# Layers one and three of a four-layer block as one stream of score steps

### What is the reference?

```python
# one row b of layer one (layer three: biases, gates on some branches, tanh GELU, no rope,
# and the context normed as well)
h = adaln(x[b], cond[b]);   q, k, v = rope(h @ Wq), rope(h @ Wk), h @ Wv     # self-attention
x[b] += softmax(q @ k.T / 4) @ v @ Wo                                        # 16 heads, 512 x 512
h = adaln(x[b], cond[b]);   q, k, v = rope(h @ Wq2), rope(ctx[b] @ Wk2), ctx[b] @ Wv2
x[b] += softmax(q @ k.T / 4) @ v @ Wo2                                       # cross-attention
x[b] += gelu(adaln(x[b], cond[b]) @ W1 + b1) @ W2 + b2                       # 256 -> 1024 -> 256
```

### What was edited?

Layers one and three no longer loop over rows. Each becomes one unrolled stream of 128 steps, eight phases (row, attention) of 16 steps; while phase p has its steps, the keys, values and queries of phase p + 1, the output projection of phase p - 1, the norms, and half of a feed-forward (up, one GELU over all hidden units, down) are issued at fixed places between half steps on each engine. q, k and v have two buffers, `hid`, `ous`, `at_tok`, `cosb` and `xnF` buffers of their own. First scores use two banks (`F`), second scores two (`S[0]`, `S[1]`), and two banks (`X`) serve all inserted work.

```diff
+PHASES = [(0, 0), (1, 0), (0, 1), (1, 1), (2, 0), (3, 0), (2, 1), (3, 1)]
+NP = len(PHASES)
+SPAN = NT * H // G
+STEPS = NP * SPAN
+FFN_AT = {3: 0, 4: 1, 7: 2, 8: 3}
...
-        F = [A[0], A[1], T[1]]
+        F = [S[2], A[1]]
+        X = [T[1], A[0]]
...
 # ScalarE
+                def exponential(s, r):
+                    i = G * s + r
+                    if s >= 2 and r == 0:
+                        act.wait_ge(pv_done.handle, pv_done.before(L, s - 1))
+                    act.wait_ge(second_psum.handle, second_psum.before(L, i + 1))
+                    act.activation(hT[:, i % 8, :], S[i % 2][:, :], ACT.Exp, scale=QSC).then_inc(exp_ready.handle, 1)
...
+                def up_out(f, j):
+                    m1 = SCOLS[L]["m1"]
+                    act.wait_ge(hid_psum.handle, hid_psum.at(L, f, j + 1))
+                    act.activation(hid[:, j, :], X[j % 2][:, :], ACT.Identity, bias=SV[:, m1 + j:m1 + j + 1]).then_inc(hid_ready.handle, 1)
+                def gelu(f):
+                    act.wait_ge(hid_ready.handle, hid_ready.at(L, f, NH))
+                    flat = hid[:, :, :].rearrange("p j n -> p (j n)")
+                    act.activation(flat, flat, {0: ACT.Gelu, 2: ACT.Gelu_apprx_tanh}[L]).then_inc(gelu_ready.handle, 1)
...
 # TensorE
+                def first_scores(u, j):
+                    p, g, t, r = u // SPAN, u // NT % 4, u % NT, (j + 2) % G
+                    i = G * u + j
+                    if i >= 2:
+                        pe.wait_ge(max_ready.handle, max_ready.before(L, i - 1))
...
+                    mm(F[i % 2][:, :], q[rows(r), g, t * P:(t + 1) * P], k[rows(r), g, :],
+                       start=True, stop=True).then_inc(first_psum.handle, 1)
...
+                    if i >= 2:
+                        pe.wait_ge(exp_ready.handle, exp_ready.before(L, i - 1))
+                    q, k = qkT[p % 2]
+                    mm(S[i % 2][:, :], k[rows(r), g, t * P:(t + 1) * P], q[rows(r), g, :],
+                       start=True, stop=True).then_inc(second_psum.handle, 1)
...
+                def first_half(p, c):
+                    if c == 1 and p - 1 in FFN_AT:
+                        down(FFN_AT[p - 1], 0)
+                        down(FFN_AT[p - 1], 1)
...
+                    if c == 10 and p + 1 < NP and not PHASES[p + 1][1]:
+                        next_queries(p + 1)
...
+                def second_half(p, c):
+                    if c == 1 and p - 1 in FFN_AT:
+                        down(FFN_AT[p - 1], 2)
+                        down(FFN_AT[p - 1], 3)
+                    if c == 4 and p + 1 < NP:
+                        next_keys(p + 1)
+                    if c == 5 and p + 1 < NP:
+                        next_values(p + 1)
+                    if c == 7 and p >= 1:
+                        if p + 1 < NP:
+                            pe.wait_ge(v_out.handle, v_out.before(L, 2 * p + 4))
+                        attended(p - 1)
+                    if c == 8 and p >= 1:
+                        project_out(p - 1)
+                    if c == 12 and late_ln(p):
...
+                        ln_turn(ln_event(L, p, True))
+                    if c == 13:
+                        if p in FFN_AT:
+                            ln_there(ln_event(L, p, True))
+                            up(FFN_AT[p], 0)
+                            up(FFN_AT[p], 1)
+                        elif 0 < p < NP - 1:
+                            next_queries(p + 1)
...
+                for u in range(4 - SPAN, STEPS + SPAN + 2):
+                    p, c, s = u // SPAN, u % SPAN, u - AHEAD
+                    for half in range(2):
+                        for j in (2 * half, 2 * half + 1):
+                            if 0 <= s < STEPS:
+                                second_scores(s, j)
+                            if 0 <= u < STEPS:
+                                first_scores(u, j)
+                        if half == 0:
+                            if 0 <= s - 1 < STEPS:
+                                products(s - 1)
+                            if 0 < u <= STEPS and u % NT == 0:
+                                max_rows(u // NT - 1)
+                            first_half(p, c)
+                        else:
+                            if c % NT == 2 and 0 <= (u - 10) // NT < GROUPS:
+                                tokens((u - 10) // NT)
+                            second_half(p, c)
...
 # VectorE
+                def maximum(u, j):
...
+                    dve.wait_ge(first_psum.handle, first_psum.before(L, i + 1))
+                    row = ROW * r + D * (1 - gg % 2)
+                    dve.tensor_reduce(negmax[:, gg % 2, t, row:row + 1], F[i % 2][:, :], AX.X, ALU.max, negate=True).then_inc(max_ready.handle, 1)
```

More of the change, by code:

```diff
@@ L313, in att @@
             return dict(v=v, n=n, t0=t0, n0=n0, h0=h0, d0=d0, a0=a0)
[L314 to L319, removed]
+        ATT = {1: [att("one", 0)],
+               3: [att("window", 0), att("topk", 1, t0=H, h0=H, d0=H // 2, a0=H // 2)]}
         NTILES = dict(topk=64, one=4, window=H)
@@ L347, in scale_shift, with early_ln, late_ln, ln_event @@
             return modc[:, 4 * mi + half:4 * mi + half + 1], modc[:, 4 * mi + 2 + half:4 * mi + 3 + half]
+        def early_ln(L, p):
+            if p in (3, 4) or p == 0:
+                return "first"
+            return "context" if L == 2 and p in (1, 2, 5, 6) else None
+        def late_ln(p):
+            return 1 <= p <= NP
+        def ln_event(L, p, late):
+            n = 1
+            for i in range(p + 1):
+                n += early_ln(L, i) is not None
+                if i < p or late:
+                    n += late_ln(i)
+            return n
+        def shift_scale(L, b, mi, half):
+            if mi is None:
+                return None, None
+            return mod[:, b, 4 * mi + half:4 * mi + half + 1], mod[:, b, 4 * mi + 2 + half:4 * mi + 3 + half]
+        def early_target(L, p):
+            if early_ln(L, p) == "first":
+                return xnT, PHASES[p + 1][0], 0
+            return cnT, None, None
+        def late_target(L, p):
+            if p in FFN_AT:
+                return xnF[L], FFN_AT[p], 1 if L == 2 else 2
+            return xnT, PHASES[p + 1][0], None if L == 2 else 1
         def copy_probs(eng, L, b, att, j):
@@ L435, in ln, with value_bias @@
                 pool.tensor_tensor(rstd[:, 1, :], rstd[:, 0, :], mhalf[:, :], ALU.pow).then_inc(rstd_ready.handle, 1)
-            def qkv(L, b, n):
[L438 to L443, removed]
+            def value_bias(L, p):
+                bo = BCOLS[L]["qkv2" if PHASES[p][1] else "qkv"] + 2 * C
+                for pair in range(2):
+                    v = vzs[p % 2][:, 2 * pair:2 * pair + 2, :, 0:D]
+                    pool.wait_ge(v_out.handle, v_out.before(L, 2 * p + pair + 1))
+                    pool.tensor_tensor(v, v, BB[:, bo:bo + C].rearrange("p (o h d) -> p o h d", o=1, d=D).to_broadcast([P, 2, H, D]),
+                                       ALU.add).then_inc(v_ready.handle, 1)
@@ new lines, in rope_cos, with rstd_at @@
+            def rope_cos(p, raw, cos, i0):
+                for m in range(2):
+                    pool.wait_ge(raw.handle, raw.before(0, 2 * p + m + 1))
+                    pool.tensor_tensor(cosb[:, m, :], left[:, i0 + m, :], ropeT[:, 0, :], ALU.mult).then_inc(cos.handle, 1)
+            def rstd_at(L, e):
+                pool.wait_ge(stats_ready.handle, stats_ready.before(L, NT * e))
+                pool.sem_inc(passed, 1)
+                step.did(pool.tensor_scalar(rstd[:, 0, :], mv[:, :, 1], EPS[L], None, ALU.add))
+                step.wait()
+                pool.tensor_tensor(rstd[:, 1, :], rstd[:, 0, :], mhalf[:, :], ALU.pow).then_inc(rstd_ready.handle, 1)
@@ new lines, in soft_layer @@
+            def soft_layer(L):
+                pool.wait_ge(prep_read.handle, prep_read.before(L, 1 + (B if GATE[L] else 0)))
+                pool.memset(vz2, 0.0).then_inc(vz2_ready.handle, 1)
+                pool.wait_ge(vz2_ready.handle, vz2_ready.before(L, 1))
+                pool.memset(vz2[:, :, :, D:D + 1], 1.0).then_inc(vz2_ready.handle, 1)
+                pool.wait_ge(vz2_ready.handle, vz2_ready.before(L, 2))
+                for p in range(-1, NP + 1):
+                    if p >= 0 and early_ln(L, p):
+                        rstd_at(L, ln_event(L, p, False))
+                    if p + 1 < NP:
+                        if L == 0:
+                            rope_cos(p + 1, k_raw, k_cos, 0)
+                        else:
+                            value_bias(L, p + 1)
+                    if late_ln(p):
+                        rstd_at(L, ln_event(L, p, True))
+                    if p + 1 < NP and L == 0:
+                        rope_cos(p + 1, q_raw, q_cos, 2)
+                    step.reset()
@@ L571, in group_out @@
                     act.wait_ge(tok_psum.handle, tok_psum.at(L, b, H // G * att["n"] + g - 1))
[L572 to L590, removed]
```

(173 more changed lines are left out.)

595 lines of the change are left out of this document (384 added, 211 removed).

### What did one profiled run look like?

How to read it: one execution, slowest core, us unless ns; L and a number is a source line. 1 busy time by engine, 2 the same in 40 slices (tenths; PEclk the granted TensorE clock), 3 DMA queues, 4 the chain that set the end, 5 groups by cost and what they waited for, 6 DMA issues and landing times.

```text
span 4224.5 us, 47958 instructions
## 1 busy us (share of the span) xinstructions
PE 3671.5 (87%) x14912; PEld 1748.7 (41%) x14912; DVE 2091.2 (50%) x4625; ACT 1549.1 (37%) x2613; POOL 488.0 (12%) x452
## 2 busy tenths in 40 slices
PE   7888888898899997888788887888988988998898
PEld 3333343333455554334343343463345336325433
DVE  4435444455222222544445444436945964784694
ACT  3334423443211221343334333324623642562462
POOL 1000000000000000000000000002411420340241
PEclk9899899998899998989999898978997998898899
DMA  2000000000200001000000000110000000000000
GB/s 83 6 1 1 6 1 1 6 1 1 91 5 5 5 7 66 1 6 1 6 1 1 6 1 1 43 51 6 1 6 6 1 1 6 6 1 6 1 1 6
DMA packets 11494, 47.36 MB, mean 11 GB/s; under 512 B 1376, under 2 KB 5728, under 8 KB 9568
## 3 DMA queue, kind: packets, MB, share of 16 engines
q1 hardware_dynamic: 10656, 42.00, 2.6%
q0 software_dynamic: 576, 2.10, 0.1%
HBM read 42.00 MB, written 2.10 MB: 10 GB/s over the span
## 4 chain that ended last, share of the span: by engine, by line
PE 74%; DVE 10%; issue 9%; ACT 4%; POOL 1%; DMA 1%; DVEq 0%; ACTq 0%; SPq 0%; POOLq 0%; another core or an unknown queue 0%
PE S L863 12%; PE A L840 7%; PE O L875 6%; PE A L1053 5%; PE S L750 4%; PE S L927 4%; PE T L967 3%; PE T L1018 3%; PE A L1004 3%; PE T L840 2%; DVE tmp L1301 2%; PE T L1063 2%; PE S L924 2%; PE A L1011 2%; PE A L947 2%
## 5 line engine op out<-in xcount | busy, mean ns | idle before, releaser
L863 PE MATMUL S<-stk 32*128 32x512 f32 x2048 | 700.0, 665 | 49.0 <-ACT pT L585 42.0
L585 ACT ACTIVATE pT<-S 128x512 f32<-128x512 f32 x1024 | 558.9, 599 | 498.0 <-PE S L863 496.6
L840 PE MATMUL A<-stk 32*128 32x512 f32 x1376 | 640.3, 686 | 68.3 <-DVE negmax L1274 36.4
L1274 DVE TENSOR_REDUCE negmax<-A 128x1 f32<-128x512 f32 x688 | 458.0, 686 | 323.7 <-PE T L840 188.7
L840 PE MATMUL T<-stk 32*128 32x512 f32 x672 | 405.3, 685 | 12.4 <-DVE negmax L1274 12.4
L863 PEld LDWEIGHTS S<-stk 32*128 32x128 f32 x2048 | 240.1, 194 | 366.7 <-ACT pT L585 290.0
L462 POOL TENSOR_TENSOR pn<-probs 128x512 f32<-128x512 f32 x256 | 325.2, 1270 | 437.6 <-ACT probs L614 437.6
L927 PE MATMUL S<-stk 32*128 32x512 f32 x512 | 311.2, 692 | 18.6 <-ACT stk L539 10.0
L1274 DVE TENSOR_REDUCE negmax<-T 128x1 f32<-128x512 f32 x336 | 230.5, 686 | 117.9 <-PE A L840 93.9
L614 ACT ACTIVATE probs<-tmp,nmax 128x512 f32<-128x512 f32 x256 | 184.8, 722 | 272.0 <-DVE tmp L1301 272.0
L840 PEld LDWEIGHTS A<-stk 32*128 32x128 f32 x1376 | 189.8, 198 | 213.6 <-DVE negmax L1274 100.8
(11 more groups left out here) (209 smaller groups left out, 5046.2 us busy)
## 6 DMA issues: line engine op xcount, KB each, us to landing
W<-in_w SPq DMA_DIRECT2D x4, 2048.0 KB, 12.8
cx<-in_ctxT SPq DMA_DIRECT2D x12, 512.0 KB, 3.9
W<-in_w SPq DMA_DIRECT2D x1, 4358.0 KB, 14.8
W<-in_w SPq DMA_DIRECT2D x1, 3328.0 KB, 16.6
stk<-in_pw SPq DMA_DIRECT2D x2, 1536.0 KB, 6.5
W<-in_w SPq DMA_DIRECT2D x1, 3072.0 KB, 13.6
stk<-in_pw SPq DMA_DIRECT2D x1, 2304.0 KB, 8.8
x_all<-in_x SPq DMA_DIRECT2D x4, 512.0 KB, 14.3
```

What stands on the lines that cost most here:

```text
L585: act.activation(hT[:, i % 8, :], S[i % NS][:, :], ACT.Exp, scale=QSC).then_inc(exp_ready.handle, 1)
L840: mm(F[i % 3][:, :], qT[rows(r), g, t * P:(t + 1) * P], kT[rows(r), g, :], start=True, stop=True).then_inc(first_psum.handle, 1)
L863: mm(S[i % NS][:, :], kT[rows(r), g, k * P:(k + 1) * P], qT[rows(r), g, :], start=True, stop=True).then_inc(second_psum.handle, 1)
L1274: dve.tensor_reduce(negmax[:, g % 2, t, row:row + 1], F[i % 3][:, :], AX.X, ALU.max, negate=True).then_inc(max_ready.handle, 1)
```

### What were the times without the change?

| | us |
|---|---|
| median of 3 runs (lowest, highest) | 4213.09 (4205.99, 4214.98) |
| the profiled execution, its own time | 4226.17 |
| span of its profile | 4224.5 |
| TensorE busy | 3671.5 (87%) |
| VectorE busy | 2091.2 (50%) |
| ScalarE busy | 1549.1 (37%) |
| mean granted TensorE clock | 0.91 |

### What was predicted before the run?

TensorE was taken to bound layers one and three. Steps, other work, idle time and bank cost gave 940 and 894 us, so 4213 - 220 gave about 3993 us; predicted 3995 us, range 3880 to 4140 us.

### What happened to the run time?

Change in run time: -5.8%.

| | before | after |
|---|---|---|
| median, us (lowest, highest) | 4214.03 (4205.99, 4218.51) | 3968.89 (3962.41, 3970.86) |
| span of the profiled execution, us | 4224.5 | 3969.2 |
| TensorE busy, us | 3671.5 | 3522.9 |
| mean granted TensorE clock | 0.91 | 0.92 |

The ratio is 0.9418, 95% interval 0.9399 to 0.9436: 245 us less.

A forecast was written before the change was run, and what follows sets the result against it.

The forecast's parts named there:

- The prediction's mechanism: Layers one and three: projections, transposes, output products and feed-forwards move between the neighbouring attention's steps, where TensorE waits for nothing else.
- The sum: Steps, other TensorE work, idle time and bank cost: layer one 940 us, 114 less; layer three 894 us, 106 less.
- The price of two banks: Score banks shrink from three to two per kind in layers one and three: 0.35 us per step, 45 us per layer.
- 530 us of steps: TensorE's score steps in layer one or three: 66 us per attention of 16 steps, eight attentions per layer.
- 0.85 of the other busy time: TensorE's work outside the steps, estimated at full clock: 325 us in layer one, 279 us in layer three.
- 40 us idle: Estimated TensorE idle time per layer, in layers one and three, from filling and draining the stream.
- 382 us of the rest: Layer one's TensorE busy time outside the steps, 912 - 530 us, estimated at 325 us at full clock.
- The way to the other side: Inserted VectorE and ScalarE instructions stop the scores: 2 us more per step, 211 us per layer, about 4415 us; slower 0.14.

### Why was the prediction right?

The prediction was 3995 us, faster; measured were 3969 us.

**The main cause.** Spreading the dependent work of projections, norms and output projections between score steps, in a stream that keeps its lag full, is what makes the new kernel faster than the old. With that work issued in one piece per phase, and everything else of the new kernel kept, it took 4215.6 us, as the kernel before did (ratio 1.0001). In layer one the piece brought 86 us more idle TensorE time and 34 us more busy time at a lower clock, 120 of the 122 us that the change had saved there; in layer three 116 of 133 us. In one piece the work costs a phase 36.6 us, between the steps 19.8 us. The prediction's mechanism, that TensorE takes this work between the steps for little more than its matmuls, is borne out: they are busy 20.9 us.

The rule that the Trainium skill gives in "Perfetto Trace Analysis", under Optimization Strategy, is that a kernel whose most contended engine changes over time may gain from interleaving its regimes. This case differs from it in one point: TensorE is the busiest engine in both regimes (between two attentions 47.93 of 63 us, VectorE 28.70), and interleaving paid 246.7 us all the same.

**What had to be paid first.** That the new stream with the work in one piece equals the old kernel is a balance: a lag (second scores run five steps behind the first) that is filled and emptied once per layer instead of eight times, against longer steps. The lag is worth more than the spreading in the new kernel's form. The old kernel with two banks per kind and the products in the middle of the step, as the new one has them, took 4835.7 us. From there, unrolling, buffers and the place of the one piece aside, the spread work alone led to 4526.4 us (the new kernel with its lag emptied in every phase), the full lag alone to 4215.6 us (the new kernel with the work in one piece), and both to 3968.9 us. So neither alone beats the old kernel; the spreading is worth 247 to 309 us, the lag 557 to 620 us. Much of the latter is the clock: in layer one the emptied lag added 291 us, about 210 of them, by an estimate from the mean clock, because the clock was at half for longer. The lag and the longer steps were not measured apart at an undisturbed clock.

**The direction** held, and so did the total. The sum had 114 us less in layer one and 106 us in layer three; cut where each layer's preparation begins (its first matmul with the condition vector), they lost 122 and 133 us. Layers two and four stayed within about 3 us, as said.

**The price of two banks was mis-sized.** The step "I allow 0.35 us for each of 128 steps, 45 us per layer" should read 0.59 us, 76 us per layer: a plain step takes 4.59 us instead of 4.0. In the old kernel, with the products at the same place in the step, three banks per kind gave 4.0 us and two gave 4.59. The mechanism behind it, that a bank of first scores is held until its maximum is done, is there: in the new kernel first scores begin 0.05 us after the maximum of their bank ends (219.94 after 219.89 us). But it was only half of it. A bank of second scores is held about as long, until its exponential is done, and the waits for exponentials, 42.0 us in layer one, are the ones that the profile counts as idle, against 1.6 us for maxima. Only both kinds together were halved, so what each costs by itself is not shown. The Trainium skill, "Perfetto Trace Analysis", Optimization Strategy, says that a gap repeating on the engine that should be saturated can mean too little buffer space; the comparison of three and two banks agrees, 0.59 us a step.

**The rest of the sum** came close partly by luck. The prediction set the old layer one at 36 to 1090 us and layer three at 1700 to 2700 us; by the starts of the preparations they end at 1132 and 2755 us. With TensorE's busy time between these marks, 965.5 and 934.0 us, the prediction's own way of adding (530 us of steps, 0.85 of the other busy time, 40 us idle, 45 us for the banks) gives 985 and 958 us, together 276 us less than before instead of 220. Measured were 997 and 968 us, 255 us less: the banks cost 62 us more than allowed, and what is neither steps nor banks came to 391 and 362 us where this way of adding has 410 and 383. The layers taken too short (56 us) thus hid most of the price of the banks. Nor has the sum a term for the lag. Its "382 us of the rest" contain the old attentions' steps of second scores alone, 19.9 us in each attention (116.37 to 136.23 us in the first), which the new stream has once per layer; the factor 0.85, given for the clock alone, had to cover them.

**Idle time was only part of the reason.** The prediction said that TensorE stands partly idle between two attentions. Its idle time fell by 38 us in layer one and 68 in layer three; most of layer one's gain is busy time that shrank, with about as many matmuls. Two things make busy time long. One is the clock, at half for about 2 x 0.08 x 1119 = 179 us of the old layer one and 2 x 0.06 x 997 = 120 us of the new, which is worth about 30 us, an estimate from the mean clocks. The other is steps of second scores alone, which took 3.86 us in the old kernel, nearly as long as a full step of 4.0 (timeline of TensorE before):

```profile
120.22 1.07 PE L875 MATMUL O<-pT,vz 128*32 128x512 f32 x8
...
124.08 1.06 PE L875 MATMUL O<-pT,vz 128*32 128x512 f32 x8
```

Such a step is a chain: products 1.00 us, three tiles of second scores 1.11 us, an exponential 0.59 us, and the fourth tile, which waits for the bank that the exponential frees, 1.12 us. TensorE counts as busy for all but about 0.6 us of it, with half the scores made.

**The way to the other side** that the prediction named, every inserted instruction of VectorE and ScalarE stopping the scores and adding 2 us to every step, did not come: outside the phases with a feed-forward the inserted work costs 19.8 us in 16 steps in all. The longest wait for an exponential was 5.3 us, behind the GELU of 3.62 us and its two table loads of 1.28 us, and there are four feed-forwards per layer.

### What carries over to other kernels?

When an engine is busy most of the time in each of several stages, look at what ends its waits between the stages: here work that forms a chain over several engines cost its matmul time when it was placed between independent steps, and nearly twice that (19.8 against 36.6 us) when it stood alone. Buffers given up for it have a price on every step, which can be measured beforehand by halving the rotation in the old kernel and reading the step. A pipeline's lag should be filled once for a long stream, since a step with half of its work may cost nearly a full one (3.86 against 4.0 us here); the two changes only paid together.

### What did the runs show of the hardware?

TensorE can be busy almost all of the time and stay at half clock. In the new kernel with its lag emptied in every phase, steps of second scores only began at a clock of 1.00 with TensorE busy 5.66 of 7.10 us; in the 24.70 us that followed it was busy 23.34 us and the clock was 0.50 (at half clock the same matmul counts as busy for about twice as long, so the two shares do not compare). Such a step took 7.10 us at half clock and 4.34 us where the clock held. In the kernel before, five such steps, busy 17.18 of 19.80 us, held 1.00; with the products moved by half a step the last three of the same five had 0.53. That order alone cost 250 us in all; the trace shows the lower clock and a wait of 1.0 us in every fourth step. What makes the clock fall in one order and not in the other, no run here shows.

The half clock makes the two-bank round trip visible as well: in the steps of first scores alone of the stream whose lag was emptied, pairs of tiles followed each other at 2.85 us, about two passes of 1.22 and 1.06 us, which overlap a little, and a maximum of 0.70 us.
